# Four graph layers in one kernel: every engine's program in a new order, groups spread over nine turns, and PSUM banks handed out anew

### Which function is being tuned?

```python
h = jnp.maximum(_layernorm(x), 0.0)
x = x + _L0_gnn_ref(h, adj, ...)   # conv1 (1 tap), conv2 (17 taps), exp(-dist) * adj @ message, GRU cell
h = jnp.maximum(_layernorm(x), 0.0)
x = x + _L1_gnn_ref(h, adj, ...)   # gate * (adj @ (h theta) * norm) + (1 - gate) * (h W_h), then elu
h = jnp.maximum(_layernorm(x), 0.0)
x = x + _L2_gnn_ref(h, adj, ...)   # h2 = layernorm(h); h + relu(adj @ h2 W_rel + b + h2 W_root)
h = jnp.maximum(_layernorm(x), 0.0)
x = x + _L3_gnn_ref(h, adj, ...)   # silu(rmsnorm((adj @ h + eps h) W1 + b1)) W2 + b2
```

### What was edited?

Every engine's list for a turn is replaced by another one. A piece of work now names its distance to the turn's number (`t.back(lag)`); TensorE's distances run from 2 to 8, so a group passes through seven turns on TensorE instead of five, nine with all engines. The banks are handed out anew. On TensorE the plain float32 products stand together in six runs in a turn instead of being scattered singly among the split products. The products are the same. The one-time preparation (gram matrix, conv2's weight parts) moves ahead of the first turn on every engine. Many waits disappear, where the order already implies them. Some small work moves or merges: the first rows of `left` go from VectorE to ScalarE, the degree's addition from VectorE to GpSimd, and VectorE's scaling of `hom` is joined with its subtraction, one instruction for each graph.

```diff
-LAG = {"N": 0, "A1": 1, "A2": 2, "B1": 3, "B2": 4, "C": 5}
-TURNS = GROUPS + LAG["C"]
+FIRST_TURN, LAST_LAG = -1, 9
...
 def turns(turn):
-    for t in range(TURNS):
-        turn(Turn(t))
+    for n in range(FIRST_TURN, GROUPS + LAST_LAG):
+        turn(Turn(n))
...
+            make_gram()
+            pe.wait_ge(gram_ready, 1)
+
             def turn(t):
-                if t.N.first: make_gram()
...
+                g = t.back(8)
+                if g.real:
+                    pe.wait_ge(right_square_ready, g.upto(-4))
+                    pe.wait_ge(silu_ready, g.steps(1, 4))
+                    per_graph(bank[7], lambda b: silu[0][:, b, :], lambda b: weight("W2", P, 0 * P), start=True, stop=False)
+                g = t.back(5)
+                if g.real:
+                    pe.wait_ge(gru_steps, g.steps(2, 2))
+                    turned(bank[0], gru).then_inc(gru_turned, 1)
+                g = t.back(7)
+                if g.real:
+                    pe.wait_ge(h3_ready, g.upto())
+                    per_graph(bank[3], lambda b: h3[:, b, :], lambda b: adj_eps[:, b, :]).then_inc(agg_done, 1)
+                g = t.back(4)
+                if g.real:
+                    pe.wait_ge(right_square_ready, g.upto())
+                    per_graph(bank[2], lambda b: left[:, b, :], lambda b: right[:, b, :]).then_inc(dist_done, 1)
...
-                g = t.C
-                if g.real:
-
-                    pe.wait_ge(agg_hi_ready, g.upto())
-                    pe.wait_ge(agg_lo_ready, g.upto())
-                    pe.wait_ge(agg_ready, g.upto())
-                    parts_product(bank[1][:, :, :], gram_hi[:, :], gram_lo[:, :], agg_hi[:, :, :], agg_lo[:, :, :],
-                                  True, True).then_inc(gram_done, 1)
...
+                g = t.back(7)
+                if g.real:
+                    pe.wait_ge(agg_lo_ready, g.upto())
+                    parts_product(bank[1][:, :, :], gram_hi[:, :], gram_lo[:, :], agg_hi[:, :, :], agg_lo[:, :, :], True, True).then_inc(gram_done, 1)
+                    split_product(bank[0][:, :, :], "W1", 0 * P, agg_hi[:, :, :], agg_lo[:, :, :]).then_inc(hidden_done, 1)
...
+            gram_parts()
+
             def turn(t):
-                if t.N.first: gram_parts()
...
+            finish_gram()
+
             def turn(t):
...
+                    for b in range(PER):
+                        last = dve.scalar_tensor_tensor(out=hom[:, b, :], in0=bank[0][:, b, :], scalar=deg_scale[:, b:b + 1],
+                                                        in1=f_het[:, b, :], op0=ALU.mult, op1=ALU.subtract)
...
-                    dve.tensor_tensor(hom[:, :, :], bank[1][:, :, :], scale, ALU.mult).then_inc(hom_ready, 1)
...
+            split_conv2()
+
             def turn(t):
-                if t.A1.first: split_conv2()
```

More of the change, by code:

```diff
@@ L93, in upto, with steps @@
         return min(self.n - back + 1, GROUPS)
-    def steps(self, step, back=0):
-        return 2 * (self.n - back) + step
+    def steps(self, k, of, back=0):
+        return min(self.n - back, GROUPS - 1) * of + k
     def transfers(self, places, back=0):
@@ L102, with __init__, back @@
 class Turn:
[L104 to L108, removed]
+    def __init__(self, n):
+        self.n = n
+    def back(self, lag):
+        return Group(self.n - lag)
 def turns(turn):
-    for t in range(TURNS):
-        turn(Turn(t))
+    for n in range(FIRST_TURN, GROUPS + LAST_LAG):
+        turn(Turn(n))
 def graph_layers(nc, d_x, d_adj, d_adj_rows, d_weights, d_split, d_columns, d_rows, d_out):
@@ L359, in _ @@
+                g = t.back(0)
+                if g.real:
+                    if g.past(1): sp.wait_ge(rows_summed, g.upto(1))
+                    sp.dma_start(adj_rows[:, :, :], d_adj_rows[:, g.n, :, :]).then_inc(rows_loaded, 16)
             turns(turn)
@@ new lines, in turn @@
+                g = t.back(4)
+                if g.real:
+                    if g.past(2): pe.wait_ge(x3_half_ready, g.steps(2, 2, 2))
+                    split_product(bank[4][:, :, :], "hh", 1 * P, h0_hi[g % 2][:, :, :], h0_lo[g % 2][:, :, :], stop=False)
+                    split_product(bank[4][:, :, :], "ih", 3 * P + 1 * P, nmp_hi[:, :, :], nmp_lo[:, :, :], start=False, stop=False)
+                    split_product(bank[4][:, :, :], "ih", 1 * P, x_conv_hi[:, :, :], x_conv_lo[:, :, :], start=False).then_inc(z_done, 1)
@@ L704, in _ @@
+                g = t.back(3)
+                if g.real:
+                    odd_conv_taps(bank[6][:, :, 0:HALF + 2], range(4, 6))
+                    odd_conv_taps(bank[6][:, :, 0:HALF + 2], range(2, 4))
             turns(turn)
@@ L779, in turn @@
-                g = t.A2
+                    act.activation(agg_hi[:, :, :], bank[3][:, :, :], ACT.Copy)
+                    act.activation(agg[:, :, :], bank[3][:, :, :], ACT.Copy).then_inc(agg_ready, 1)
+                g = t.back(3)
+                if g.real:
+                    act.wait_ge(dist_done, g.upto())
+                    act.activation(masked[:, :, :], bank[2][:, :, :], ACT.Exp).then_inc(affinity_ready, 1)
+                g = t.back(4)
+                if g.real:
+                    act.wait_ge(h1_turned, g.upto())
+                    act.activation(h1[:, :, :], bank[2][:, :, :], ACT.Relu).then_inc(h1_ready, 1)
@@ L780, in turn @@
+                g = t.back(6)
+                if g.real:
+                    act.wait_ge(hidden_done, g.steps(1, 4))
+                    act.activation(hidden[0][:, :, :], bank[0][:, :, :], ACT.Identity, bias=column("h0")).then_inc(hid_ready, 1)
+                g = t.back(4)
+                if g.real:
+                    act.activation(h1_hi[:, :, :], bank[2][:, :, :], ACT.Relu).then_inc(h1_hi_ready, 1)
+                g = t.back(3)
                 if g.real:
                     act.wait_ge(nmp_done, g.upto())
-                    if g.past(1): act.wait_ge(z_done, g.upto(1))
@@ L997, in turn @@
-                g = t.N
+                    dve.wait_ge(norm0_moments_steps, g.steps(1, 2))
+                    dve.sem_inc(dve_held, 1)
+                    for b in range(PER):
+                        last = dve.bn_aggr(norm0.moments[:, b, :], norm0.stats[:, b, :])
+                    last.then_inc(norm0_moments_steps, 1)
+                g = t.back(5)
+                if g.real:
+                    dve.wait_ge(norm2_moments_steps, g.steps(1, 2))
+                    dve.sem_inc(dve_held, 1)
+                    for b in range(PER):
+                        last = dve.bn_aggr(norm2.moments[:, b, :], norm2.stats[:, b, :])
+                    last.then_inc(norm2_moments_steps, 1)
@@ new lines, in turn @@
+                g = t.back(4)
+                if g.real:
+                    dve.wait_ge(tanh_z_ready, g.upto())
+                    dve.wait_ge(h_less_n_ready, g.upto())
+                    dve.scalar_tensor_tensor(out=gru[:, :, :], in0=gate_z[:, :, :], scalar=1.0, in1=h_less_n[:, :, :],
+                                             op0=ALU.add, op1=ALU.mult).then_inc(gru_steps, 1)
+                g = t.back(7)
+                if g.real:
+                    dve.wait_ge(silu_tanh_ready, g.steps(1, 3))
+                    dve.scalar_tensor_tensor(out=silu[0][:, :, :], in0=silu[0][:, :, :], scalar=1.0, in1=hidden[0][:, :, :],
+                                             op0=ALU.add, op1=ALU.mult).then_inc(silu_ready, 1)
@@ new lines, in turn @@
+                g = t.back(4)
+                if g.real:
+                    dve.wait_ge(gru_steps, g.steps(1, 2))
+                    dve.scalar_tensor_tensor(out=gru[:, :, :], in0=gru[:, :, :], scalar=0.5, in1=candidate[:, :, :],
+                                             op0=ALU.mult, op1=ALU.add).then_inc(gru_steps, 1)
+                g = t.back(7)
+                if g.real:
+                    dve.wait_ge(hid_ready, g.steps(3, 3))
+                    dve.tensor_tensor(hidden[3][:, :, :], hidden[3][:, :, :], rms_wide[:, :, :], ALU.mult).then_inc(scaled_ready, 1)
@@ new lines, in turn @@
+                g = t.back(2)
+                if g.real:
+                    dve.wait_ge(h0_ready, g.upto())
+                    dve.scalar_tensor_tensor(out=h0_lo[g % 2][:, :, :], in0=bank[1][:, :, :], scalar=0.0, in1=h0_hi[g % 2][:, :, :].bitcast(F32),
+                                             op0=ALU.max, op1=ALU.subtract).then_inc(h0_lo_ready, 1)
+                g = t.back(5)
+                if g.real:
+                    dve.wait_ge(norm2_scale_steps, g.steps(2, 2))
+                    dve.scalar_tensor_tensor(out=norm2_bias[:, :], in0=norm2.moments[:, :, 0], scalar=-1.0, in1=norm2.scale[:, :],
+                                             op0=ALU.mult, op1=ALU.mult).then_inc(bias2_ready, 1)
@@ new lines, in turn @@
+                g = t.back(7)
+                if g.real:
+                    dve.wait_ge(silu_tanh_ready, g.steps(2, 3))
```

(105 more changed lines are left out.)

1167 lines of the change are left out of this document (458 added, 709 removed).

### What did one profiled run look like?

One profiled execution on the slowest core, in us unless ns is written; L12 is line 12 of the kernel. 1 busy time (PEld: TensorE's weight loads), 2 busy tenths in 40 slices (PEclk: granted clock), 3 DMA queues, 4 the chain that ended last, 5 costly groups with the idle time before them and its releaser, 6 DMA issues.

```text
span 1294.5 us, 26946 instructions
## 1 busy us (share of the span) xinstructions
PE 1226.0 (95%) x8668; PEld 1129.9 (87%) x8668; DVE 1145.1 (88%) x3106; ACT 843.0 (65%) x1734; POOL 616.4 (48%) x686
## 2 busy tenths in 40 slices
PE   2999999999999999999999999999999999999665
PEld 2988999999999999999999999999999999998555
DVE  6588999999999999999999999999999999988763
ACT  1556667677676766777667676766767767676442
POOL 4344445544544455455445545544555454444421
PEclk9999999999999999999999999999999999999877
DMA  4010001111100011111001111100011100000000
GB/s 150 1 50 25 9 26 34 34 34 34 34 16 19 34 33 34 34 34 34 9 26 34 34 34 34 34 10 26 34 34 34 33 34 26 4 23 17 9 9 17
DMA packets 19289, 38.29 MB, mean 30 GB/s; under 512 B 2256, under 2 KB 2256, under 8 KB 19024
## 3 DMA queue, kind: packets, MB, share of 16 engines
q1 hardware_dynamic: 19152, 36.57, 8.4%
HBM read 28.18 MB, written 8.39 MB: 28 GB/s over the span
## 4 chain that ended last, share of the span: by engine, by line
PE 83%; DVE 9%; issue 5%; ACT 1%; DMA 1%; POOL 0%; DVEq 0%; SPq 0%; POOLq 0%; ACTq 0%
PE bank L372 23%; PE bank L384 18%; PE bank L385 17%; PE bank L386 17%; PE bank L378 4%; PE bank L592 2%; DVE perceptron L1161 2%; PE bank L667 1%; DVE hom L1137 1%; DVE h0n L973 1%; DVE silu L1172 1%; DMA rows<-in_rows_dram 1%; DVE hom L1132 1%; DVE norm_stats L961 1%; DVE mix L1154 1%
## 5 line engine op out<-in xcount | busy, mean ns | idle before, releaser
L1358 POOL TENSOR_TENSOR h_less_n<-h,candidate 128x512 f32<-128x512 f32 x32 | 41.1, 1286 | 329.6 <-ACT candidate L918 329.6
L384 PE MATMUL bank<-c_hi,weights_hi 128*128 128x256 f32 (+1 forms) x544 | 163.6, 301 | 0.0
L386 PE MATMUL bank<-c_hi,weights_lo 128*128 128x256 f32 (+1 forms) x544 | 156.5, 288 | 0.0
L385 PE MATMUL bank<-c_lo,weights_hi 128*128 128x256 f32 (+1 forms) x544 | 156.1, 287 | 0.0
L372 PEld LDWEIGHTS bank<-weights,silu 128*128 128x128 f32 x1024 | 127.5, 200 | 24.8 <-DVE silu L1172 22.2
L372 PE MATMUL bank<-weights,silu 128*128 128x128 f32 x1024 | 133.8, 287 | 9.1 <-DVE silu L1172 7.7
L1275 POOL TENSOR_TENSOR norm_scale<-norm_scale,minus_half 128x4 f32<-128x4 f32 x128 | 133.9, 1046 | 10.7
L1333 POOL TENSOR_TENSOR rms_scale<-mean_square,minus_half 128x4 f32<-128x4 f32 x32 | 33.3, 1041 | 216.7 <-DVE mean_square L1101 216.7
L384 PEld LDWEIGHTS bank<-c_hi,weights_hi 128*128 128x128 f32 x544 | 103.7, 191 | 0.4 <-issue 0.3
L385 PEld LDWEIGHTS bank<-c_lo,weights_hi 128*128 128x128 f32 x544 | 103.2, 190 | 0.1
L386 PEld LDWEIGHTS bank<-c_hi,weights_lo 128*128 128x128 f32 x544 | 103.1, 190 | 0.0
(11 more groups left out here) (225 smaller groups left out, 4344.0 us busy)
## 6 DMA issues: line engine op xcount, KB each, us to landing
x_in<-in_x_dram SPq DMA_DIRECT2D x32, 256.0 KB, 2.7
adj<-in_adj_dram SPq DMA_DIRECT2D x32, 256.0 KB, 3.0
adj_rows<-in_adj_rows_dram SPq DMA_DIRECT2D x32, 256.0 KB, 3.7
out_dram<-result SPq DMA_DIRECT2D x32, 256.0 KB, 2.0
perceptron<-in_split_dram SPq DMA_DIRECT2D x1, 1088.0 KB, 10.2
perceptron<-in_split_dram SPq DMA_DIRECT2D x1, 944.0 KB, 5.2
weights<-in_weights_dram SPq DMA_DIRECT2D x1, 640.0 KB, 6.3
rows<-in_rows_dram SPq DMA_DIRECT2D x1, 256.0 KB, 7.9
```

The lines of the kernel that those rows point to most:

```text
L384: pe.matmul(out, a_hi, hi, start=start, stop=False, skip_group_check=True)
L385: pe.matmul(out, a_hi, lo, start=False, stop=False, skip_group_check=True)
L386: return pe.matmul(out, a_lo, hi, start=False, stop=stop, skip_group_check=True)
L1358: pool.tensor_tensor(h_less_n[:, :, :], h0[g % 2][:, :, :], candidate[:, :, :], ALU.subtract).then_inc(h_less_n_ready, 1)
```

### How fast was the old version?

| what | before |
|---|---|
| median of 3 runs | 1298.65 us |
| profiled execution: its time, its span | 1296.33 us, 1294.5 us |
| busy over the span: TensorE, VectorE, ScalarE, GpSimd | 1226.0, 1145.1, 843.0, 616.4 us |
| stretch 600 to 637.5 us: TensorE, VectorE, ScalarE, GpSimd busy | 37.46, 35.22, 26.18, 18.86 us |
| stretch 0 to 20, 20 to 40 us: TensorE busy | 2.61, 13.46 us |
| stretch 1200 to 1280 us: TensorE busy, by 20 us | 10.37, 12.61, 12.66, 14.49 us |
| granted TensorE clock, same four stretches | 0.74, 0.91, 0.80, 0.69 |
| GpSimd prepares the parts of conv2's weights | 19.29 to 29.00 us |
| first group's normalised tile (VectorE) is done | 27.85 us |

### What did the forecast say?

TensorE was taken to bound the middle of the run. 1298.65 - 8 (waits) + 4 (start) gave about 1294 us, put at 1292 us for possible small help at the ends, with a range of 1272 to 1315 us.

### Faster or slower?

Run time went down by 3.7%.

The kernel takes 1249.32 us after the change (1248.8 to 1251.27, four runs) beside 1298.2 us (1296.71 to 1299.07) for the kernel before: the ratio is 0.9627 [0.9611, 0.9644], 49 us less. The predicted range began at 1272 us; the direction was right, the size was not.

What follows compares the result with a forecast made beforehand.

Steps and rivals of the forecast that it cites:

- The ends were expected to bring little: Fill and drain: remaining products about the same, last group's chain with the same links; some microseconds either way.
- Two waits of TensorE in the middle: Full turns: waits of 0.14 and 0.20 us mostly removed, about 0.3 us in some 28 turns, 8 us.
- Changes of kind nearly free: TensorE's switches between plain and split matmuls: ten fewer in a turn save 0.1 us at most.
- A loss of 4 us at the start: Start: first group's norm now behind the gram matrix on VectorE and conv2 parts on GpSimd, about 4 us lost.
- New waits in every turn and a slower drain, the side to 1315 us: Every turn and drain: TensorE waits 0.5 us anew, longer pipeline drains slower, about 1315 us; chance of slower 0.31.
- 1 us less work in a turn: VectorE in each turn: loses about 1 us of work, which keeps it off the path.

### Why the time came out at 1249 us and not at 1292

The main cause is the drain, the end of the run in which the last groups pass through the remaining layers. From the last group's x1, the sum that ends its first layer, to its result the new kernel takes 62.8 us and the old one 84.5: 21.7 of the 46.5 us between the two profiled spans. With 31 of the 32 groups left out, the same stretch takes 67.6 us in the old lists and 62.3 in the new ones. So neighbouring groups cost 16.9 us of the old drain, and 0.5 us of the new one. They cost it by the order of the engines' fixed lists, which one run shows for one place: with only x3, the third layer's sum, and its norm put back behind pieces of other groups in VectorE's last turns, the new kernel took 1255.71 us, 6.4 us more. The rest of the 16.4 us is not taken apart piece by piece, and some of it can be TensorE's clock, which was 0.77 between x1 and result before and 0.89 after.

- **The ends were expected to bring little, as the last group's chain has the same links. This step failed.** The links are nearly the same (the own chain is 5.3 us shorter), but the chain doesn't run at the length of its links. In the old lists a fixed order put x3 of one group behind scaling and silu of the group ahead, which is in its fourth layer. From the third layer's product to h3, the normalised input of the fourth layer, it took 11.65 us; in the new lists it takes 5.97, and in the old lists with one group alone 5.88. In a full turn TensorE is busy all the same with other groups' products, 37.46 of 37.50 us; in the drain it waited 4.38 us for this h3, and the delay comes again for the last group, where the step took 10.81 us. The step was worth 21.7 us and had been put at nearly nothing.
- **Two waits of TensorE in the middle: right mechanism, size too small.** They were read as 0.34 us a turn and put at 8 us in all; a turn got 0.49 us shorter (37.44 to 36.95), about 15 us. With the two products moved in the old order and nothing else, the kernel took 1282.74 us, 15 us less, at a turn of 36.94 us. The gap read ahead of the first silu product was only part of the loss: that product itself was stretched, its step to the next being 0.92 us instead of 0.81 in the trace.
- **Changes of kind nearly free: right.** Ten fewer in a turn were counted, where the timelines show nine. Twelve runs of plain products in a turn give 36.94 us, four give 36.95.
- **A loss of 4 us at the start: right in sign.** The first conv1 tile came at 35.5 us instead of 33.1, 2.5 us later. The fill paid it back, for which the sum had no term: TensorE idled 0.17 us from 60 to 120 us instead of 5.03, and the sixth group's x1 came 9.6 us earlier than before.
- **New waits in every turn and a slower drain, the side to 1315 us: did not come.** TensorE is busy 37.00 of 37.00 us in the stretch from 600 us. VectorE, for which 1 us less work in a turn was put down, is busy 33.15 us there, where it was 35.22 of 37.50.
- **Not in the prediction: the clock.** In the last 100 us of the old kernel the granted clock was between 0.71 and 0.93 by 20 us. Unread products in TensorE's waits held it at 1.00 for 60 us and made the old kernel 8.4 us faster. The Trainium skill says of this ("TensorE: Matmul & The Clock Gate", section "What's actually happening") that "the default state is throttled, and activity releases the throttle"; the trace agrees, 1.00 with the products and 0.71 to 0.93 without. Of these 8.4 us, 6.8 lie between x1 and result, which still took 77.7 us, and the step from the third layer's product to h3 was 11.65 us as before: the clock is not what held it.

The sum of the profiled spans, 46.5 us: 14.7 the full turns, 16.4 the neighbours in the drain, 5.3 the last group's own chain, and 10 the fill and the first empty turns. The first three are shown by runs. The 10 us are read from the two traces alone. From the first group's x1 to the sixth's the new kernel gains 10.1 us, of which 2.5 are five full turns' 0.49; from the thirtieth's to the last one's it gains 4.1, of which 1.0 are full turns. TensorE's wait ahead of the last GRU transposes was 5.58 us before; in the new list it is 2.54 us and stands at the silu product just ahead of them. No run isolates these parts.

It stays open which order in the old lists would have had the drain's gain. Two tries moved x3 ahead in the last three turns and made the kernel slower, by 9.4 and 3.9 us: each put another piece in front of the norm's bias in VectorE's list, in one the result of the group ahead, in the other its scaling and silu. Middle and drain are separate: with the two products of the middle moved, x1 to result stayed at 84.8 us, and the second try cost 4.4 us on top of that edit, where it had cost 3.9.

### What carries over to other kernels?

Read a kernel that works on several groups at once in three stretches, and put the drain's cost down by the wait between a product and the piece that reads it, not by the links of a chain. One group run alone tells how long the chain is without neighbours, and the difference is what the neighbours cost. In the middle, a gap of a few tenths of a microsecond on the bounding engine is worth its size times the turns, and the piece behind the gap has to be measured too. Moving one piece ahead in a fixed list can make a drain slower, because whatever now stands ahead of the next link becomes the wait.

### What did the hardware show beside?

More work made the end faster: with unread products the granted clock was 1.00, 1.00, 1.00, 0.95 and 0.88 in the last 100 us, and 8.4 us were saved. The 32 pieces of the silu products took 5.5 to 6.7 us in the old drain, against 3.57 in a full turn of the old kernel with the first of them moved next to the others.

VectorE's first mix piece takes 0.69 us in the run with one group and 1.60 us in the median of the kernel before. In a full turn it lies over GpSimd's additions on tiles of the same size, in the timeline 628.90 to 630.50 us beside 628.20 to 629.95. The Trainium skill ("SBUF — State Buffer", section "Who interferes with whom") says that a VectorE instruction with two SBUF inputs contends with a GpSimd instruction that reads SBUF; the trace agrees, 0.69 us alone and 1.60 beside it.
